# Order only: earlier copies of weight groups, hidden products ahead of the last pair's residue

## The chip, the cores and the metric

The kernel runs on 8 NeuronCores of one Trainium2 chip, four on each of two dies. Each core works on its own 512 rows of the output and no core waits for another. The metric is device time in microseconds, that of the slowest core.

## What is computed

One transformer block after the post-layernorm scheme: attention with one head over 4 sequences of 1024 tokens and 128 features, then a mixture of 64 experts with a shared expert.

```python
Q = x @ W1 + b1;  K = x @ W2 + b2;  V = x @ W3 + b3
attn = softmax(einsum('bse,bte->bst', Q, K) / sqrt(128))
x = layernorm(x + einsum('bst,bte->bse', attn, V) @ W4 + b4)

scores = sigmoid(x @ gate_w.T)             # 64 experts, 8 groups
# 4 best groups by the sum of their 2 best, 8 best experts in them
w = scores[chosen] / sum * 2.5
for e in range(64):                        # F = 64
    y += w[:, e] * ((silu(x @ We_gate[e]) * (x @ We_up[e])) @ We_down[e])
y += (silu(x @ Ws_gate) * (x @ Ws_up)) @ Ws_down
x = layernorm(x + y)
```

## The kernel before, in words

Core c takes half of sequence c // 2 as queries and all of it as keys and values. Matrices that need more than one pass of TensorE are split into a high part in a reduced format and a residue (x - high), and a product is three matmuls: high x high, low x high, high x low (`split3`, lines 232 to 234). So every operand costs a copy, on ScalarE (line 689), and a subtraction for the residue, on VectorE for activations (line 1162) and on GpSimd for weights (line 850).

The experts are taken two at a time, side by side in the 128 partitions: 32 pairs q = 1 to 32, and q = 0 is the shared expert. Two pairs share a weight group g = (q - 1) // 2, loaded in one transfer of 384 KB. Twelve groups are loaded at the start; groups 12 to 15 follow later in the places of groups 0 to 3 (`load_group`), once the down products of those are done. Every pair runs through all engines:

- TensorE: `gate(q)` into a bank of PSUM, `up(q)` into another.
- ScalarE: `silu(q)` from the gate's bank (line 777), `split_group(g)`, the copy of a weight group, and `split_hidden(q)`, the high part of the hidden product (both line 689).
- GpSimd: `rest_of_group(g)`, the residue of a group, and `weigh(q)`, silu(q) times the routing weights of the two experts (line 897), for two pairs of three and for all from 27 on.
- VectorE: `hidden(q)`, the product with the up part, in PSUM (line 1153; for every third pair `gate(q)` on line 1143 and then `hidden(q)` on line 1157), and `rest_of_hidden(q)`, its residue (line 1162), after ScalarE's high part.
- TensorE: `down(q)`, which adds to one bank over all pairs.
- SP: from pair 5 on the routing weights of each pair are read back from memory, broadcast over the partitions, two transfers of 128 KB a pair (`load_spread`, line 377), into one of 8 slots. Pairs 1 to 4 get them by a matmul with a chooser (`spread(q)`).

There are semaphores between the engines and no scheduler: the order on each engine is the order in which the code is written, by hand and by a few tables. `LOADS_BEHIND` says behind which pair's broadcasts SP issues a late group load, `REST_BEHIND` behind which pair's place GpSimd makes the next group's residue, `split_after` in which step of its loop ScalarE copies a group, `TURNED_AT` before which gate TensorE turns the routing weights. In its loop TensorE takes `up(q)`, `gate(q + 8)`, `down(q - 4)`. `up(q)` may overwrite its bank after the residue of pair q - 4, `up_bank_free`. `gate(q + 8)` waits for the residue of its weight group.

## Time and profile before

| | us |
|---|---|
| median of 3 runs | 137.56 (136.86 to 138.11) |
| the profiled execution | 136.62 |
| its span on the slowest core, 7 | 134.8 |
| spans of the other cores | 133.0 to 134.6 |
| TensorE busy in the span | 111.5 (83%) |
| VectorE, ScalarE, GpSimd busy | 85.6, 72.7, 67.3 |

The span runs from the first to the last instruction of a core. PE is TensorE (PEld its weight loads), DVE VectorE, ACT ScalarE, POOL GpSimd, SP the engine that issues the transfers. In a row of windows there stand, for one stretch of time, the busy microseconds and (number of instructions) of PE, PEld, DVE, ACT and POOL, then the clock granted to TensorE as a share of 2.4 GHz, the busy share of the DMA engines and what they moved in GB/s. In rows in order of time there stand start, duration, engine, line, operation and, in brackets, the idle time before it and what ended it. Matmuls are pipelined: the distance of their starts is their cost, not their duration. The rows are of core 7 where no other is named.

### The profile page before, as it was taken

The numbers are of one execution on the slowest core, as the hardware profiler recorded it, in microseconds if no ns is written. First come the engines' busy times: TensorE is split into PE (matmuls) and PEld (weight loads), VectorE is DVE, ScalarE is ACT, GpSimd is POOL, SyncE is SP. The second block draws the span as 40 slices with busy tenths as digits, with TensorE's granted clock in tenths as the row PEclk, the third lists the DMA queues.
The fourth block names the chain that finished last, engine by engine and source line by source line (L and its number), as shares of the span: only waits on it lengthen the run. The fifth ranks groups of instructions, "written<-read, shape, count | busy, mean of one in ns | idle before, by whom it ended". The sixth has DMA issues, their size and how long they took to land.

```text
span 134.8 us, 1722 instructions; the slowest of 8 cores (133.0 to 134.8 us)
## 1 busy us (share of the span) xinstructions
PE 111.5 (83%) x515; PEld 84.6 (63%) x515; DVE 85.6 (64%) x228; ACT 72.7 (54%) x132; POOL 67.3 (50%) x53
## 2 busy tenths in 40 slices
PE   6697999989999999749939864999699998687570
PEld 2595899957867756528637542776567875454360
DVE  1266998658988985726704265546767676766883
ACT  4166899942599885433405056537576633133353
POOL 0037830899005499800091906295999999300000
PEclk9999999999999999995995999599999999999996
DMA  4999994000000025879962026524161613000002
GB/s 124 210 269 293 325 331 184 0 5 0 0 0 0 5 47 205 185 205 230 244 206 83 0 80 185 153 74 142 35 205 38 199 52 133 0 0 0 0 0 78
DMA packets 7737, 15.25 MB, mean 113 GB/s; under 512 B 1264, under 2 KB 1648, under 8 KB 7728
## 3 DMA queue, kind: packets, MB, share of 16 engines
q1 hardware_dynamic: 7728, 15.15, 38.3%
q8 instruction: 4, 0.07, 0.2%
q14 instruction: 5, 0.04, 0.1%
HBM read 14.75 MB, written 0.39 MB: 112 GB/s over the span
## 4 chain that ended last, share of the span: by engine, by line
issue 27%; DVE 24%; POOL 19%; PE 15%; ACT 9%; DMA 3%; SPq 0%; DVEq 0%; POOLq 0%
POOL w_lo L850 8%; ACT hid_hi L689 8%; DVE ps L1153 7%; POOL act_g L897 6%; POOL gated L892 4%; DMA x_tok<-x 3%; PE ps L471 3%; PE ps L232 3%; PE ps L234 2%; DVE ps L1157 2%; PE ps L233 2%; DVE ps L1143 2%; PE ps L481 2%; POOL rstd L854 1%; DVE hid_lo L1162 1%
## 5 line engine op out<-in xcount | busy, mean ns | idle before, releaser
L689 ACT ACTIVATE hid_hi<-ps 128x512 fp32r<-128x512 f32 (+2 forms) x36 | 20.9, 585 | 40.5 <-DVE ps L1153 27.1
L850 POOL TENSOR_TENSOR w_lo<-w_raw,shared_room 128x768 fp32r<-128x768 f32 x12 | 21.9, 1831 | 30.5 <-ACT shared_room L689 22.5
L1162 DVE TENSOR_TENSOR hid_lo<-ps,hid_hi 128x512 fp32r<-128x512 f32 x31 | 21.4, 691 | 21.1 <-ACT hid_hi L689 21.1
L232 PE MATMUL ps<-x1T_hi,shared_room 128*128 128x512 f32 (+1 forms) x49 | 22.2, 453 | 11.5 <-DVE hid_lo L1162 6.2
L234 PE MATMUL ps<-x1T_hi,w_lo 128*128 128x512 f32 (+1 forms) x69 | 27.4, 396 | 0.0
L897 POOL TENSOR_TENSOR act_g<-act_g,w_spread 128x512 f32<-128x512 f32 x20 | 25.4, 1292 | 0.2 <-DMA w_spread<-w_scratch 0.2
L232 PEld LDWEIGHTS ps<-x1T_hi,shared_room 128*128 128x128 f32 x49 | 9.9, 202 | 19.5 <-DVE hid_lo L1162 10.1
L233 PE MATMUL ps<-x1T_lo,shared_room 128*128 128x512 f32 (+1 forms) x49 | 20.4, 416 | 0.0
L1153 DVE TENSOR_TENSOR ps<-act_g,ps 128x512 f32<-128x512 f32 x19 | 13.1, 687 | 10.3 <-POOL act_g L897 10.3
L777 ACT ACTIVATE act_g<-ps 128x512 f32<-128x512 f32 x28 | 16.5, 597 | 4.5 <-PE ps L234 4.0
L234 PEld LDWEIGHTS ps<-x1T_hi,w_lo 128*128 128x128 f32 x69 | 13.8, 200 | 2.9
L234 PE MATMUL ps<-hid_hi,w_lo 128*128 128x512 f32 x31 | 12.6, 407 | 0.0
L232 PE MATMUL ps<-hid_hi,shared_room 128*128 128x512 f32 x23 | 9.6, 418 | 2.3 <-DVE hid_lo L1162 2.3
L233 PEld LDWEIGHTS ps<-x1T_lo,shared_room 128*128 128x128 f32 x49 | 10.1, 206 | 1.6
L850 POOL TENSOR_TENSOR w_lo<-w_raw,w_hi 128x768 fp32r<-128x768 f32 x4 | 7.3, 1847 | 5.8 <-ACT w_hi L689 5.8
L689 ACT ACTIVATE shared_room<-w_raw 128x768 fp32r<-128x768 f32 x12 | 9.9, 845 | 0.0
L233 PE MATMUL ps<-hid_lo,shared_room 128*128 128x512 f32 x23 | 9.3, 404 | 0.0
L232 PE MATMUL ps<-x1T_hi,w_hi 128*128 128x512 f32 (+1 forms) x20 | 7.3, 365 | 0.2 <-ACT gated L689 0.2
L850 POOL TENSOR_TENSOR shared_room<-x_tok,shared_room 128x512 fp32r<-128x512 f32 x2 | 2.6, 1281 | 9.3 <-ACT shared_room L689 9.3
L234 PEld LDWEIGHTS ps<-hid_hi,w_lo 128*128 128x128 f32 x31 | 6.2, 199 | 1.5
L232 PEld LDWEIGHTS ps<-hid_hi,shared_room 128*128 128x128 f32 x23 | 4.3, 188 | 4.4 <-DVE hid_lo L1162 3.6
L233 PE MATMUL ps<-x1T_lo,w_hi 128*128 128x512 f32 (+1 forms) x20 | 7.0, 350 | 0.0
(185 smaller groups left out, 217.4 us busy)
## 6 DMA issues: line engine op xcount, KB each, us to landing
w_spread<-w_scratch SPq DMA_DIRECT2D x56, 128.0 KB, 3.0
w_raw<-w_pairs SPq DMA_DIRECT2D x16, 384.0 KB, 9.8
x_tok<-x SPq DMA_DIRECT2D x2, 256.0 KB, 4.7
then<-then_in SPq DMA_DIRECT2D x1, 384.0 KB, 5.9
out<-x_tok SPq DMA_DIRECT2D x2, 128.0 KB, 1.7
first<-first_in SPq DMA_DIRECT2D x1, 194.0 KB, 2.4
w_scratch<-w_rows SPq DMA_DIRECT2D x1, 128.0 KB, 2.3
```

Source lines behind the costliest of these rows:

```text
L232: nc.tensor.matmul(to, lhs[0], rhs[0], start=start, stop=False)
L233: nc.tensor.matmul(to, lhs[0], rhs[1], start=False, stop=False)
L234: return nc.tensor.matmul(to, lhs[1], rhs[0], start=False, stop=stop)
L471: mm = nc.tensor.transpose(cols(TURN[j] + h, t), probs[:, j, k * P:(k + 1) * P], ident)
L481: nc.tensor.matmul(ps[:, PV[j], 0:2 * P], xv_hi[:, k, :], pT[j][:, k, :, :].rearrange("p s d -> p (s d)"), start=(k == 0), stop=False)
L689: return nc.scalar.activation(to, of, ACT.Copy, **more)
L777: nc.scalar.activation(silu_of(q), ps[:, gate_bank(q), :], ACT.Silu).then_inc(sem["silu_sb"], 1)
L850: return nc.gpsimd.tensor_tensor(to, a, hi.bitcast(F32), ALU.subtract)
L892: nc.gpsimd.tensor_tensor(gated_slot(q), silu_of(q), up_of(q), ALU.mult).then_inc(sem["gated_pool"], 1)
L897: nc.gpsimd.tensor_tensor(silu_of(q), silu_of(q), w_spread[:, spread_slot(q), :], ALU.mult).then_inc(sem["weighted_sb"], 1)
L1153: v.tensor_tensor(hidden_of(q), silu_of(q), hidden_of(q), ALU.mult).then_inc(sem["hid_sb"], 1)
L1162: v.tensor_tensor(to, hidden_of(q), hid_hi[units(q), hid_slot(q), :].bitcast(F32), ALU.subtract).then_inc(sem["hid_lo_sb"], 1)
```

## The change

Five orders are changed, nothing is computed otherwise. On ScalarE the high parts of pairs 0 to 5 and the copies of groups 9 and on move ahead of silus. On VectorE `hidden(q)` comes ahead of `rest_of_hidden(q - 1)`. On TensorE `spread(3)` moves ahead of gate(13), up(7) behind down(1), the turn of the routing weights behind gate(12), and in the attention stage the transposes of the other half of x ahead of `queries(1)`. SP issues the late group loads behind pairs 9, 12, 17 and 20. GpSimd makes the residues of groups 9 to 15 behind other pairs. A third and a fourth bank serve for `spread`, and some waits on banks name another pair for that.

```diff
-LOADS_BEHIND = (12, 14, 16, 19)
-REST_BEHIND = (7, 9, 12, 13, 16, 19, 22)
+LOADS_BEHIND = (9, 12, 17, 20)
+REST_BEHIND = (9, 10, 13, 16, 19, 22, 24)
...
-        SPREAD = (4, 7)
-        LATE_UP = (3, 1, 5, 4)
+        SPREAD = (4, 7, 5, 7)
+        LATE_UP = (3, 1, 4, 5)
...
             queries(0)
-            queries(1)
             pe.wait_ge(sem["x_other_in"], 16)
             turn_x(range(4, KT))
+            queries(1)
...
             shared_down()
-            up(7)
+            spread(3)
             gate(13)
             gate(14)
             down(1)
-            spread(3)
+            up(7)
             down(2)
...
+            split_hidden(0)
             silu(12)
-            split_hidden(0)
             split_group(7)
-            split_hidden(1)
+            for q in range(1, 4):
+                split_hidden(q)
+            silu(13)
             split_group(8)
-            silu(13)
-            split_hidden(2)
             silu(14)
-            split_hidden(3)
+            split_group(9)
             silu(15)
             split_hidden(4)
+            split_hidden(5)
             silu(16)
-            split_hidden(5)
-            for q in range(6, 9):
-                split_hidden(q)
+            split_hidden(6)
+            split_hidden(7)
+            split_group(10)
+            split_hidden(8)
...
             query_lo(0)
-            query_lo(1)
             shifts(range(2, 4))
...
             turned_x_lo(3, half(xT_lo, 1), ps[:, X_TURN[2], :], half(xT_hi, 1))
+            query_lo(1)
...
             for q in range(6, LAST):
-                rest_of_hidden(q - 1)
                 if not weighted_on_pool(q):
                     gate(q)
                 hidden(q)
+                rest_of_hidden(q - 1)
...
-TURNED_AT = 12
+TURNED_AT = 13
...
-    return {9: 9, 10: 10, 11: 12, 12: 14, 13: 16, 14: 18, 15: 20}[g]
+    return {11: 9, 12: 11, 13: 13, 14: 16, 15: 18}[g]
```

ScalarE from the copy of group 7 on, before. `hid_hi` rows are `split_hidden`, `act_g` rows are silus, `shared_room<-w_raw` rows are copies of a weight group, whose number stands in the wait (`w_in7` for group 7):

```order
L689 ACTIVATE shared_room<-w_raw 128x768 [waits w_in7]
L689 ACTIVATE hid_hi<-ps 128x512 [waits hid_sb]
L689 ACTIVATE shared_room<-w_raw 128x768 [waits w_in8]
L777 ACTIVATE act_g<-ps 128x512 [waits gate_ps]
L689 ACTIVATE hid_hi<-ps 128x512 [waits hid_sb]
L777 ACTIVATE act_g<-ps 128x512 [waits gate_ps]
L689 ACTIVATE hid_hi<-ps 128x512 [waits hid_sb]
L777 ACTIVATE act_g<-ps 128x512 [waits gate_ps]
L689 ACTIVATE hid_hi<-ps 128x512 [waits hid_sb]
L777 ACTIVATE act_g<-ps 128x512 [waits gate_ps]
L689 ACTIVATE hid_hi<-ps 128x512 [waits dn_ps,hid_sb] x4
```

The same place on ScalarE in the changed kernel:

```order
L687 ACTIVATE shared_room<-w_raw 128x768 [waits w_in7]
L687 ACTIVATE hid_hi<-ps 128x512 [waits hid_sb] x3
L779 ACTIVATE act_g<-ps 128x512 [waits gate_ps]
L687 ACTIVATE shared_room<-w_raw 128x768 [waits w_in8]
L779 ACTIVATE act_g<-ps 128x512 [waits gate_ps]
L687 ACTIVATE shared_room<-w_raw 128x768 [waits w_in9]
L779 ACTIVATE act_g<-ps 128x512 [waits gate_ps]
L687 ACTIVATE hid_hi<-ps 128x512 [waits hid_sb]
L687 ACTIVATE hid_hi<-ps 128x512 [waits dn_ps,hid_sb]
L779 ACTIVATE act_g<-ps 128x512 [waits gate_ps]
L687 ACTIVATE hid_hi<-ps 128x512 [waits dn_ps,hid_sb] x2
L687 ACTIVATE shared_room<-w_raw 128x768 [waits w_in10]
```

The high parts of pairs 1 to 3 are in one piece, that of pair 5 is ahead of silu(16), the last silu here, and groups 9 and 10 are copied here, which before came in the loop, behind silu(17) and silu(18).

GpSimd before, from the residue of group 12 on. `act_g` rows are weighings, and the wait names the slot of the pair's broadcast (`spread_in5` is pair 18 here, `spread_in3` pair 24):

```order
L850 TENSOR_TENSOR w_lo_49<-w_raw,shared_room 128x768 [waits w_hi_sb]
L897 TENSOR_TENSOR act_g<-act_g,w_spread 128x512 [waits spread_in5,silu_sb]
L897 TENSOR_TENSOR act_g<-act_g,w_spread 128x512 [waits spread_in6,silu_sb]
L850 TENSOR_TENSOR w_lo_49<-w_raw,shared_room 128x768 [waits w_hi_sb]
L897 TENSOR_TENSOR act_g<-act_g,w_spread 128x512 [waits spread_in0,silu_sb]
L897 TENSOR_TENSOR act_g<-act_g,w_spread 128x512 [waits spread_in1,silu_sb]
L850 TENSOR_TENSOR w_lo_49<-w_raw,shared_room 128x768 [waits w_hi_sb]
L897 TENSOR_TENSOR act_g<-act_g,w_spread 128x512 [waits spread_in3,silu_sb]
L915 TENSOR_TENSOR x1<-x1T_hi,x1T_lo 128x512 [waits x1T_lo_sb]
```

GpSimd in the changed kernel:

```order
L901 TENSOR_TENSOR act_g<-act_g,w_spread 128x512 [waits spread_in5,silu_sb]
L901 TENSOR_TENSOR act_g<-act_g,w_spread 128x512 [waits spread_in6,silu_sb]
L854 TENSOR_TENSOR w_lo_49<-w_raw,shared_room 128x768 [waits w_hi_sb]
L901 TENSOR_TENSOR act_g<-act_g,w_spread 128x512 [waits spread_in0,silu_sb]
L901 TENSOR_TENSOR act_g<-act_g,w_spread 128x512 [waits spread_in1,silu_sb]
L854 TENSOR_TENSOR w_lo_49<-w_raw,shared_room 128x768 [waits w_hi_sb]
L901 TENSOR_TENSOR act_g<-act_g,w_spread 128x512 [waits spread_in3,silu_sb]
L854 TENSOR_TENSOR w_lo_49<-w_raw,shared_room 128x768 [waits w_hi_sb]
L919 TENSOR_TENSOR x1<-x1T_hi,x1T_lo 128x512 [waits x1T_lo_sb]
```

Behind the weighings of pairs 18 and 19 stands now the residue of group 13, before that of group 14; behind 21 and 22 now 14, before 15; and 15 is behind pair 24. Each residue is one to three pairs later among the weighings than before.

## Rows read from the trace of the kernel before

**Rows 1.** Spans and mean granted clock of two cores

```profile
core 4: 133.0 us, clock 0.980
...
core 7: 134.8 us, clock 0.953
```

**Rows 2.** Windows of core 7, the dense stretch and the expert stretch

```profile
12.00:49.00 37.00, 35.85 (x226) 29.70 (x224) 30.51 (x114) 28.63 (x54) 20.59 (x17) 1.00 0.29 93
49.40:128.10 78.70, 63.90 (x237) 45.80 (x237) 46.11 (x73) 34.80 (x62) 43.76 (x31) 0.93 0.39 114
```

**Rows 3.** TensorE in order of time, at the first long wait

```profile
58.09 0.40 PE L233 MATMUL ps<-x1T_lo,shared_room 128*128 128x512 f32 x1
58.32 0.39 PE L234 MATMUL ps<-x1T_hi,w_lo 128*128 128x512 f32 x1
60.61 0.78 PE L232 MATMUL ps<-x1T_hi,shared_room 128*128 128x512 f32 x1 [1.90 <-DVE hid_lo L1162]
61.19 0.63 PE L233 MATMUL ps<-x1T_lo,shared_room 128*128 128x512 f32 x1
61.62 0.63 PE L234 MATMUL ps<-x1T_hi,w_lo 128*128 128x512 f32 x1
```

**Rows 4.** Who waited for whom: us in total, times, longest us

```profile
POOL w_lo L850 <- ACT shared_room L689: 22.5, 6, 11.1
...
PE ps L232 <- DVE hid_lo L1162: 9.6, 13, 1.9
...
PE ps L232 <- POOL w_lo L850: 5.2, 4, 2.2
```

**Rows 5.** ScalarE in order of time

```profile
58.75 0.60 ACT L777 ACTIVATE act_g<-ps 128x512 f32<-128x512 f32 x1 [2.73 <-PE ps L234]
59.24 0.59 ACT L689 ACTIVATE hid_hi<-ps 128x512 fp32r<-128x512 f32 x1
...
66.81 0.85 ACT L689 ACTIVATE shared_room<-w_raw 128x768 fp32r<-128x768 f32 x1
```

**Rows 6.** The page, parts 5 and 6: residues, weighings, broadcasts

```profile
L850 POOL TENSOR_TENSOR w_lo<-w_raw,shared_room 128x768 fp32r<-128x768 f32 x12 | 21.9, 1831 | 30.5 <-ACT shared_room L689 22.5
...
L897 POOL TENSOR_TENSOR act_g<-act_g,w_spread 128x512 f32<-128x512 f32 x20 | 25.4, 1292 | 0.2 <-DMA w_spread<-w_scratch 0.2
...
w_spread<-w_scratch SPq DMA_DIRECT2D x56, 128.0 KB, 3.0
```

**Rows 7.** The chain that ended last, one pair of its last third

```profile
117.40 0.70 DVE ps L1153
...
118.12 0.61 ACT hid_hi L689
...
118.75 0.03 DVE hid_lo L1162
...
119.36 0.70 DVE ps L1153
```

**Rows 8.** Windows: core 4 twice, then core 7 twice

```profile
50.00:62.00 12.00, 9.06 (x33) 6.34 (x32) 6.46 (x10) 4.91 (x9) 4.92 (x4) 0.90 0.70 172
62.00:70.00 8.00, 5.75 (x23) 4.33 (x22) 3.37 (x5) 1.97 (x4) 3.05 (x2) 0.94 0.96 240
...
50.00:62.00 12.00, 9.06 (x34) 6.45 (x33) 6.39 (x11) 5.58 (x10) 6.64 (x5) 0.94 0.71 190
62.00:70.00 8.00, 5.75 (x21) 4.28 (x20) 3.80 (x6) 2.42 (x4) 2.27 (x2) 0.87 0.94 255
```

**Rows 9.** First broadcasts issued: core 4, then core 7

```profile
47.34 10.06 SPq L377 DMA_DIRECT2D w_spread<-w_scratch  x16
...
49.17 9.19 SPq L377 DMA_DIRECT2D w_spread<-w_scratch  x15
```

**Rows 10.** VectorE in order of time, in the attention stage

```profile
9.00 1.06 DVE L943 SCALAR_TENSOR_TENSOR shared_room<-ps,a_bias,shared_room 128x256 fp32r<-128x256 f32 x2 [0.77 <-ACT shared_room L717]
...
10.65 0.68 DVE L933 TENSOR_TENSOR shared_room<-ps,shared_room 128x512 fp32r<-128x512 f32 x1
```

More of the change, by code:

```diff
@@ L188, in block_kernel @@
         KEPT_UP = (1, 3)
-        SPREAD = (4, 7)
-        LATE_UP = (3, 1, 5, 4)
+        SPREAD = (4, 7, 5, 7)
+        LATE_UP = (3, 1, 4, 5)
         WT_BANK = 7
         SUM = 6
-        LAST_UP = (4, 2)
+        LAST_UP = (5, 2)
         Y_TURN = (0, 7, 1, 3)
@@ L338, in up_bank_free @@
                 return sem["up_sb"], {3: 1, 4: 2, 5: 4, 6: 3}[q]
-            return rest_done({7: 0, 8: 3}.get(q, q - 4))
+            return rest_done({7: 1, 8: 3}.get(q, q - 4))
         def spread_bank(q):
-            return SPREAD[(q - 1) % 2]
+            return SPREAD[q - 1]
         def hidden_of(q):
@@ L631, in spread @@
                 else:
-                    pe.wait_ge(*rest_done(q - 2))
+                    pe.wait_ge(*rest_done({3: 0, 4: 2}[q]))
                 nc.tensor.matmul(hidden_of(q), choose(q), wT[:, :], start=True, stop=True).then_inc(sem["spread_ps"], 1)
@@ L653, in _ @@
             turn_weights()
-            for q in range(TURNED_AT, 13):
-                gate(q)
             up(5)
@@ L714, in _, with queries @@
             act.wait_ge(sem["a_bias_sb"], 1)
-            for c in range(2):
+            def queries(c):
                 act.wait_ge(sem["a_ps"], c + 1)
                 nc.scalar.activation(part(aT_hi, c), ps[:, A_BANK[c], 0:2 * P], ACT.Identity, bias=a_bias[:, 0:1]).then_inc(sem["a_hi_sb"], 1)
+            queries(0)
             turned_x(3, half(xT_hi, 1), ps[:, X_TURN[2], :])
+            queries(1)
             values(1)
@@ L822, in _ @@
                     silu(q + LEAD)
-                for g in range(9, NG):
+                for g in range(11, NG):
                     if split_after(g) == q:
@@ L1180, in _ @@
             hidden(1)
-            gate(5)
             hidden(2)
+            hidden(3)
             rest_of_hidden(1)
             rest_of_hidden(2)
-            hidden(3)
+            rest_of_hidden(3)
+            gate(5)
             hidden(4)
-            rest_of_hidden(3)
             rest_of_hidden(4)
```

## The prediction, made before the changed kernel was run

> **What bounds the kernel now.** I read the spans of the cores first, then busy time by stretch, the list of waits, and last the order of time on each engine in the expert stage.
>
> The slowest core is core 7 with 134.8 us; core 4 has 133.0 [rows 1]. The reported time of that execution is 136.62, so 1.8 us lie around the span; the median of the three runs is 137.56, 0.9 more.
>
> The stages fall apart into two. From 12 to 49 us TensorE is busy 35.85 of 37.00 us at granted clock 1.00. From 49.4 (the end of `shared_down`) to 128.1 (the last pair's down product) it is busy 63.90 of 78.70 at 0.93 [rows 2]. So the slack is in the second stretch, and there I count what TensorE has to do: 20 gates (pairs 13 to 32), 26 ups (7 to 32), 31 downs, each three matmuls of 512 columns, and 2 chooser products, together 233. (The row counts 237, since the last up is cut in halves and one matmul of `shared_down` reaches in.) At full clock one follows another after 0.23 us (58.09 to 58.32) [rows 3]; I use 0.233, since such rows alternate between 0.23 and 0.24. 233 x 0.233 = 54.3 us. The stretch takes 78.7, so 24.4 us are lost.
>
> Where: TensorE waits for VectorE's residue 9.6 us in 13 places and for GpSimd's weight residue 5.2 us in 4 [rows 4]; each wait costs a quarter of a microsecond more in draining and restarting, 17 x 0.27 = 4.6; and the granted clock falls to 1.2 GHz three times, after such waits, for about 8 matmuls each at 0.43 apart (61.19 to 61.62) instead of 0.23 [rows 3]: 3 x 8 x 0.20 = 4.8. Sum 24.2, which accounts for the loss.
>
> What makes each wait is an order, not an amount of work:
> - TensorE issues nothing between 58.32 + 0.23 and 60.61 [rows 3]. It is to do up(9), whose bank is free after the residue of pair 5. ScalarE's copy of hidden 5 stands behind silu(16), which waits 2.73 us for gate(16); the copy follows at 59.24 [rows 5]. The hidden product was long there.
> - GpSimd waits 22.5 us in 6 places for ScalarE's copies of weight groups, 11.1 in one [rows 4]. The copy of group 9 stands behind silu(17) and starts at 66.81 [rows 5], though the group was one of the twelve loaded at the start. GpSimd then needs 1.83 us for the group's residue, and 1.29 for each weighing [rows 6].
> - In the last third VectorE is a chain: hidden 0.70, ScalarE's copy 0.61, the residue for 119.36 - 118.75 = 0.61, then the next hidden, one pair in 119.36 - 117.40 = 1.96 us [rows 7], where TensorE needs 6 matmuls, 1.40, once no gates are left.
>
> **The change, part by part.** It adds and removes nothing: each engine has the same instructions. So no term is a duration, all are waits.
>
> *Hidden ahead of the last residue.* In VectorE's loop, hidden(q) comes before rest(q-1), so ScalarE's copy of q-1 runs beside hidden(q). The chain of 1.96 becomes two instructions of 0.60 (the distance of a residue's start to that of the hidden behind it, which waits for nothing else [rows 7]). A pair costs VectorE 1.2, with the gate product of every third pair 1.4 to 1.5. TensorE's 2.09 with gates, 1.40 without, becomes the bound. TensorE then waits only in the first pairs.
>
> *Copies ahead of silus, group copies early.* Copies 1 to 3 are ahead of silu(13), copies 4 and 5 ahead of silu(16), and group 9 is copied right behind silu(14). ScalarE per pair: 2 x 0.49 (58.75 to 59.24 [rows 5]) and half a group copy of 0.98, 1.5 us, below 2.09. What stays open at the start: down(1) waits for hidden 1, 2, 3 and rest 1; down(4) for the chain through spread(4), hidden, copy and rest; up(9) for rest(5). Each of those chains is 0.70 + 0.61 + 0.7 long against 1.4 to 1.9 of matmuls in front of it, so about 0.5 us remain at each, with the restart 2.0 in all. Bounds: 0, and 3 if each keeps a whole microsecond.
>
> *GpSimd.* Its amount: from 54.1 us 20 weighings of 1.29, 7 residues of 1.83 and one sum, 40 us, so it could be done at 94, ahead of TensorE (104). But every group's residue is now behind a later weighing (group 14 behind pair 22's, where the last gates of the loop, 29 on, wait for it). A weighing waits for its broadcast row pair. That is what is late next, and it is the term with the widest bounds.
>
> *Broadcasts and loads.* SP issues the 56 broadcasts in order, and now four group loads earlier among them (behind pairs 9, 12, 17, 20). The first of those waits for down(2), the second for down(4); both are done before SP comes there, so nobody waits. Before pair 22's broadcasts land, 18 pairs x 262 KB = 4.72 MB and 4 x 393 KB = 1.57 MB have to move. While SP issues broadcasts without a pause (50 to 62 us) core 7 moves 190 GB/s and core 4 172; with three group loads among them (62 to 70 us) 255 and 240 [rows 8]. I take the first rate for the broadcasts and the second for the loads. The first broadcast is issued at 49.17 on core 7, 47.34 on core 4 [rows 9], and I add 2.1 for its flight (3.0 from issue to landing [rows 6], of which 0.7 to 0.9 is one transfer at these rates). Core 7: 49.2 + 24.8 + 6.2 + 2.1 = 82.3. Core 4: 47.3 + 27.4 + 6.5 + 2.1 = 83.3. When they are wanted: up(9) at 49.44 + 32 x 0.233 + 1.9 = 58.8, up(21) 12 pairs of 2.10 later at 84.0, gate(29) at 84.7, less 1.9 for the residue and 1.3 for the weighing: 81.5 on core 7, 79.7 on core 4, which runs 1.8 ahead throughout. So pair 22 is 0.8 late on core 7 and 3.6 late on core 4. Bounds: 0, if the loads overlap better; and 6.3, if core 4 moves all 6.29 MB at its lower rate: 47.3 + 36.6 + 2.1 = 86.0. That eight cores keep the memory busy for 35 us on end is in no row, and it could be slower still; at 150 GB/s, an eighth less, pair 22 lands at 91.3, 11.6 late. I take 3.6, from the row with the same mixture of transfers.
>
> The Trainium skill ("HBM Reference", section Specifications) gives each core of a pair about 358 GB/s. By that no broadcast would be late and the sum would be the one of core 7 without this term. The rows stand well below it, and they decide.
>
> *The clock.* Three half-clock stretches become at most one, behind the short waits at 50 to 59 us: 1.6 us or 0. It does not add to late broadcasts, which only wait less then.
>
> *Attention stage.* The transposes of the other half of x go ahead of queries(1), ahead of three matmuls, and VectorE's second query residue, half of 1.06, goes behind the split of that half, which starts at 10.65 [rows 10] and releases the scores. Gain 0.5, bounds 0 and 0.7 (those three matmuls at 0.23); TensorE is dense behind it, so it carries through. Turning the routing weights one gate later costs 0 to 0.3 us; VectorE is busy with other products, and I take 0.
>
> **Sum.** Core 7: 134.8 - 24.4 + 2.0 - 0.5 + 1.6 (clock, larger than 0.8) = 113.5. Core 4, which loses the same between its own ends: 133.0 - 24.4 + 2.0 - 0.5 = 110.1, and 3.6 makes 113.7. With 1.8 around it 115.5 against the profiled execution, with 0.9 to the median 116.4. Forecast: 116.4 us. A difference under 1% (1.4 us) could not be told from none.
>
> **The rivals.**
> 1. *The broadcasts bound the expert stage.* For it: the DMA engines would work without a pause from 49 to 90 us, and residues now queue behind weighings. Against it: a pair needs 1.4 to 1.5 us of transfer against 2.1 of matmuls. Price: the bound above and beyond, 119 to 125.
> 2. *The clock falls short in the dense stretch.* If TensorE is granted a mean of 0.93, as over the whole second stretch now [rows 2], its 54.3 us cost 54.3 x 0.07 / 0.93 = 4.1 more, and a deeper cut would cost more in proportion: 118 to 129. Against it: 1.00 from 12 to 49 us with TensorE all but dense [rows 2]. The Trainium skill ("TensorE: Matmul & The Clock Gate", Part 1) has a peak-current limit at 13/16 of the clock once three cores of a die run dense matmuls; by it these matmuls would cost 12.5 us more, 127 to 129 in all. The stretch from 12 to 49 should show it by that rule, and does not.
> 3. *Slower than before.* If the granted clock fell to 1.2 GHz as soon as TensorE is dense for long, each matmul would cost 0.20 more. It decides from (134.8 - 113.5) / 0.20 = 106 of the 233 matmuls on; with all of them at half clock the time is 116 + 46 = 162. For it: half-clock stretches exist at 60 to 88 us. Against it: each follows a wait, and waits go away.
> 4. *The order does only part.* Group copies come early, but residues sit behind later weighings, so TensorE's waits on GpSimd stay and only the VectorE and ScalarE waits go (9.6 + 13 x 0.27 and one clock stretch, 15 us): 122 to 128.
>
> **How the numbers follow.** Forecast with its bounds (112.5 to 119) 0.72; under 112.5 0.02; broadcasts as bound (119 to 125) 0.14; cases 2 and 4 beyond the forecast (122 to 134) 0.08; no difference 0.02; slower 0.02. The low end is 111.9 without late broadcasts or clock loss, + 1.8, less another microsecond of early gaps; the high end takes in the 6.3 of the lower rate (110.1 + 6.3 + 2.7 = 119.1) and most of the way to 150 GB/s (110.1 + 11.6 + 2.7 = 124.4). Range 112.5 to 123; outside it are about 0.14. Faster 0.96, same 0.02, slower 0.02.
>
> **What would show it.** Right: TensorE busy over 95% from 59 us on with starts 0.23 apart; the wait of GpSimd on ScalarE under 5 us; in the last third a pair in 1.4 us; no more than one half-clock stretch. The DMA term: a few waits of TensorE on GpSimd's residue at gates 27 to 31, and GpSimd waiting for broadcasts. Wrong: if TensorE's waits sit on VectorE in the loop, the VectorE step is wrong; if TensorE's matmuls lie wider than 0.23 apart with no wait between, the clock is.

## The result, and the profile after

The changed kernel takes 114.08 us (113.64 to 115.23 in 4 executions), the kernel before, beside it on the same chip, 137.51 (136.86 to 138.11 in 4). The ratio is 0.831, interval 0.824 to 0.838. The forecast was 116.4. On two other chips, in the experiments below, the same kernel took 122.8 and 122.7, because there many cores were granted a lower clock, most of them from 15 to 17 us on. So there are two questions: what made the gain, and what takes 8.6 us of it back elsewhere. The mean clock of a core in one execution was either 0.94 or more, or 0.79 to 0.84 (three cores of all lay between); wherever I compare sizes of waits or spans, only cores of the first kind stand against each other.

First the profiled execution of the result, 113.93 us. Its slowest core is now core 1; the answer on the cores:

```profile
core 1: 112.2 us, clock 1.000
...
core 4: 110.5 us, clock 0.989
...
core 7: 110.0 us, clock 0.988
```

The page, slowest core (busy tenths in 40 slices, the chain that ended last, the groups that answer to [rows 6]):

```profile
PE   5999999999989999999889999999888999999950
PEclk9999999999999999999999999999999999999999
...
PE 50%; DMA 15%; SPq 11%; POOL 11%; DVE 4%; issue 4%; ACT 3%; POOLq 0%; DVEq 0%
...
L901 POOL TENSOR_TENSOR act_g<-act_g,w_spread 128x512 f32<-128x512 f32 x20 | 25.6, 1299 | 5.8 <-DMA w_spread<-w_scratch 5.8
...
L854 POOL TENSOR_TENSOR w_lo<-w_raw,shared_room 128x768 fp32r<-128x768 f32 x12 | 22.2, 1847 | 8.5 <-DVE masked L1077 8.0
...
w_spread<-w_scratch SPq DMA_DIRECT2D x56, 128.0 KB, 5.4
```

GpSimd's idle time ahead of its residues fell from 30.5 to 8.5 us, and the 22.5 us behind ScalarE's copies [rows 4, 6] are no longer in it. Its weighings wait 5.8 us for broadcasts instead of 0.2, and a broadcast is 5.4 us from issue to landing instead of 3.0: the transfers did come late, as forecast. The chain that ended last passes through SP's queue and the transfers for a quarter of its length (DMA 15%, SPq 11%), but that is not what they cost: TensorE's own gaps, below, put it at 1.25 us on this core.

The windows of core 1 (columns as before) and its list of waits for the expert stretch:

```profile
48.10:104.50 56.40, 54.62 (x233) 42.94 (x233) 44.74 (x73) 35.13 (x62) 43.87 (x31) 1.00 0.67 159
50.00:62.00 12.00, 11.15 (x46) 8.44 (x47) 9.45 (x15) 8.38 (x16) 8.79 (x7) 1.00 0.85 201
62.00:70.00 8.00, 8.00 (x36) 6.49 (x35) 6.27 (x11) 6.81 (x12) 7.27 (x6) 1.00 1.02 249
70.00:90.00 20.00, 19.07 (x82) 14.91 (x81) 14.07 (x22) 11.44 (x20) 18.45 (x14) 1.00 0.86 198
```

```profile
POOL act_g L901 <- DMA w_spread<-w_scratch: 5.8, 7, 1.7
...
PE ps L232 <- POOL w_lo L854: 0.9, 2, 0.6
...
PE ps L232 <- DVE hid_lo L1166: 0.8, 2, 0.5
...
POOL w_lo L854 <- ACT shared_room L687: 0.5, 1, 0.5
```

The stretch from the end of `shared_down` (48.10) to the end of the last down product (105.44, below) is 57.3 us long; on core 7 before it was 78.7 [rows 2]. TensorE waits 0.8 us for VectorE instead of 9.6, 0.9 for GpSimd instead of 5.2, and GpSimd 0.5 for ScalarE instead of 22.5 [rows 4]. The granted clock is 1.00 where it was 0.93.

TensorE's rows on core 1 where it still loses time, and the last pair:

```profile
54.34 0.40 PE L234 MATMUL ps<-x1T_hi,w_lo 128*128 128x512 f32 x1
55.24 0.50 PE L232 MATMUL ps<-hid_hi,w_hi 128*128 128x512 f32 x1 [0.50 <-DVE hid_lo L1166]
...
56.50 0.39 PE L234 MATMUL ps<-x1T_hi,w_lo 128*128 128x512 f32 x1
57.20 0.50 PE L232 MATMUL ps<-x1T_hi,shared_room 128*128 128x512 f32 x1 [0.31 <-DVE hid_lo L1166]
...
78.67 0.39 PE L234 MATMUL ps<-x1T_hi,w_lo 128*128 128x512 f32 x1
79.35 0.50 PE L232 MATMUL ps<-x1T_hi,shared_room 128*128 128x512 f32 x1 [0.29 <-POOL w_lo L854]
...
83.38 0.39 PE L234 MATMUL ps<-x1T_hi,w_lo 128*128 128x512 f32 x1
84.41 0.50 PE L232 MATMUL ps<-x1T_hi,shared_room 128*128 128x512 f32 x1 [0.64 <-POOL w_lo L854]
...
95.65 0.40 PE L232 MATMUL ps<-hid_hi,shared_room 128*128 128x512 f32 x1
...
97.05 0.40 PE L232 MATMUL ps<-hid_hi,shared_room 128*128 128x512 f32 x1
...
105.44 0.22 PE L232 MATMUL ps<-shared_room,hid_hi 128*128 128x128 f32 x1
```

From one start to the next is 0.23 where nothing is missing. The distances of 0.90 and 0.70 (down(4) and up(9), for VectorE's residue) and of 0.68 and 1.03 (gates 27 and 29, for GpSimd's) are 0.67, 0.47, 0.45 and 0.80 too long, and the matmul of down(1) at 50.05 starts 0.45 behind the one before it, 0.22 too long. The early gaps come to 1.4 us, the late ones to 1.25. Behind each of the five the next start is 0.33 away instead of 0.23, which adds 0.1 each. None is followed by matmuls 0.43 apart, as at 61.19 before [rows 3]. A pair near the end takes 97.05 - 95.65 = 1.40, where it took 1.96 [rows 7].

### The profile page after: what moved, and what is told of

It is laid out like the page before. It is cut to its first block, busy times and chain, and to the rows that moved or that the text cites. A ratio compares the mean times of both kernels' runs of the same rounds, so it can differ in the third digit from the quotient of the medians.

```text
span 112.2 us, 1722 instructions; the slowest of 8 cores (110.0 to 112.2 us)
## 1 busy us (share of the span) xinstructions
PE 103.8 (93%) x515; PEld 82.7 (74%) x515; DVE 84.5 (75%) x228; ACT 73.2 (65%) x132; POOL 67.6 (60%) x53
## 4 chain that ended last, share of the span: by engine, by line
PE 50%; DMA 15%; SPq 11%; POOL 11%; DVE 4%; issue 4%; ACT 3%; POOLq 0%; DVEq 0%
DMA w_spread<-w_scratch 13%; PE ps L232 12%; PE ps L234 11%; PE ps L233 11%; SPq L377 10%; POOL w_lo L854 5%; POOL act_g L901 4%; PE ps L471 3%; PE ps L409 2%; PE ps L481 2%; DMA w_scratch<-w_rows 2%; PE ps L402 2%; POOL rstd L858 1%; ACT L779 1%; SPq L371 1%
## 5 line engine op out<-in xcount | busy, mean ns | idle before, releaser
L234 PE MATMUL ps<-x1T_hi,w_lo 128*128 128x512 f32 (+1 forms) x69 | 26.1, 378 | 0.0
L232 PE MATMUL ps<-x1T_hi,shared_room 128*128 128x512 f32 (+1 forms) x49 | 19.5, 398 | 1.3 <-POOL w_lo L854 0.9
L233 PE MATMUL ps<-x1T_lo,shared_room 128*128 128x512 f32 (+1 forms) x49 | 19.1, 390 | 0.0
L1157 DVE TENSOR_TENSOR ps<-act_g,ps 128x512 f32<-128x512 f32 x19 | 13.1, 692 | 5.8 <-PE ps L234 3.7
L234 PEld LDWEIGHTS ps<-x1T_hi,w_lo 128*128 128x128 f32 x69 | 12.9, 188 | 2.6
L232 PEld LDWEIGHTS ps<-x1T_hi,shared_room 128*128 128x128 f32 x49 | 9.2, 188 | 4.9 <-POOL w_lo L854 1.8
L233 PEld LDWEIGHTS ps<-x1T_lo,shared_room 128*128 128x128 f32 x49 | 9.2, 189 | 2.0
L232 PE MATMUL ps<-hid_hi,shared_room 128*128 128x512 f32 x23 | 9.1, 394 | 0.0
L1147 DVE TENSOR_TENSOR ps<-act_g,ps 128x512 f32<-128x512 f32 x8 | 5.5, 691 | 2.3 <-PE ps L234 2.2
```

What stands on the lines that cost most here:

```text
L232: nc.tensor.matmul(to, lhs[0], rhs[0], start=start, stop=False)
L233: nc.tensor.matmul(to, lhs[0], rhs[1], start=False, stop=False)
L234: return nc.tensor.matmul(to, lhs[1], rhs[0], start=False, stop=stop)
L1147: v.tensor_tensor(hidden_of(q), silu_of(q), hidden_of(q), ALU.mult).then_inc(sem["late_gated_sb"], 1)
L1157: v.tensor_tensor(hidden_of(q), silu_of(q), hidden_of(q), ALU.mult).then_inc(sem["hid_sb"], 1)
```

## The experiments

Each ran with the kernel before beside it, and kernels of one set on one chip. The whole is in this table; a count is of cores over all timed executions, and cores of one execution are not independent of each other. "Full" is the median span of the cores whose mean clock was 0.94 or more, "low" that of the cores below 0.87, with their number out of all.

| kernel | chip | time, median (range) | full | low, count |
|---|---|---|---|---|
| before | second | 138.81 (136.34 to 141.21) | 133.7 | 137.0, 18 of 88 |
| VectorE's loop alone | second | 131.26 (125.46 to 131.91) | 122.8 | 129.5, 8 of 40 |
| all but VectorE's loop | second | 127.16 (126.08 to 127.91) | 121.1 | 124.3, 40 of 48 |
| group tables of before | second | 130.88 (130.34 to 131.39) | 121.4 | 128.3, 34 of 40 |
| residue table of before | second | 122.59 (122.50 to 123.82) | 111.0 | 120.0, 44 of 56 |
| before | third | 138.29 (137.81 to 140.46) | 133.9 | 138.1, 4 of 56 |
| the change | third | 122.81 (122.00 to 122.90) | 110.9 | 120.2, 38 of 48 |
| its attention order undone | third | 114.51 (113.94 to 122.25) | 111.3 | 120.3, 2 of 32 |
| attention order alone | third | 141.00 (140.78 to 141.35) | 133.8 | 138.2, 26 of 32 |
| broadcasts of half width | third | 122.30 (121.80 to 123.35) | 111.0 | 120.1, 18 of 32 |
| before | fourth | 140.39 (137.13 to 141.46) | 133.4 | 137.9, 14 of 56 |
| the change | fourth | 122.73 (122.55 to 123.33) | 110.9 | 120.4, 28 of 32 |
| TensorE's attention order kept | fourth | 115.29 (114.98 to 122.57) | 111.7 | 120.6, 2 of 40 |
| the copies' attention order kept | fourth | 122.86 (121.93 to 122.96) | 111.2 | 120.0, 20 of 40 |
| attention order and residue table undone | fourth | 122.59 (113.40 to 122.88) | 110.9 | 120.3, 10 of 32 |

The chip of the result is the first; there the change had 0 of 32 cores low and a full span of 111.1.

### 1. VectorE's loop alone

The kernel before with this:

```diff
             for q in range(6, LAST):
-                rest_of_hidden(q - 1)
                 if not weighted_on_pool(q):
                     gate(q)
                 hidden(q)
+                rest_of_hidden(q - 1)
```

> Kernel before with one edit: in VectorE's loop hidden(q) comes ahead of rest_of_hidden(q-1). Everything else stays. Theory A (the prediction's: VectorE's order and the group copies each hold back a part of the time, and neither is enough alone): the last third runs at 1.4 us a pair instead of 1.96, some 4.5 us, and some of the waits for the residue before that go, the waits of TensorE on GpSimd's group residues stay: 124 to 131 us. Rival B (the group copies behind silus carry the change; VectorE's order matters in the last third alone): 132 to 134. Rival C (VectorE's order carries it): under 121.

The median, 131.26, lies just above theory A's range because one pair of cores was low in four of five executions; the one without took 125.46, inside it. Full cores go from 133.7 to 122.8 us. Of the 22.6 us between before (133.7) and the change (111.1) this is 10.9, nearly half. The waits on core 5 say what is left:

```profile
ACT hid_hi L689 <- DVE ps L1153: 19.9, 13, 4.0
POOL w_lo L850 <- ACT shared_room L689: 18.8, 5, 8.4
DVE ps L1153 <- POOL act_g L897: 16.3, 5, 4.5
...
PE ps L232 <- DVE hid_lo L1162: 8.3, 6, 3.4
```

TensorE still waits 8.3 us "for VectorE", but in 6 places instead of 13 and up to 3.4 at once. Read upwards, the rows are one chain: TensorE waits for the residue, ScalarE's high part for VectorE's product, VectorE 16.3 us for GpSimd's weighing, and GpSimd 18.8 for ScalarE's copies of weight groups. The wait that ends last was named VectorE in both cases; its cause lay three engines back.

### 2. All but VectorE's loop

The changed kernel with the loop of before:

```diff
             for q in range(6, LAST):
+                rest_of_hidden(q - 1)
                 if not weighted_on_pool(q):
                     gate(q)
                 hidden(q)
-                rest_of_hidden(q - 1)
```

> Changed kernel with VectorE's loop as before: rest_of_hidden(q-1) ahead of hidden(q), all other orders as changed. Theory A: VectorE is a chain of 1.96 us a pair for pairs without a gate product and 2.7 for those with one, a mean of 2.2, from pair 6 to the end: 26 x 2.2 = 57 us against TensorE's 54 in the loop, and the last third has nothing to hide it: 121 to 127 us. Rival B: under 119. Rival C: over 130.

Theory A, though 127.16 is just outside its range: every execution had low cores. Full cores: 121.1, so 10.0 above the change. What is put back is the loop alone; ahead of it VectorE keeps the changed kernel's order for pairs 1 to 5. Core 2, waits:

```profile
DVE hid_lo L1166 <- ACT hid_hi L687: 18.7, 28, 1.0
...
POOL act_g L901 <- DMA w_spread<-w_scratch: 9.9, 8, 3.0
...
PE ps L232 <- DVE hid_lo L1166: 6.5, 12, 1.0
```

The residue waits for its copy in 28 pairs, 0.67 each, and its rows on VectorE are the chain of [rows 7] again:

```profile
96.59 0.69 DVE L1166 TENSOR_TENSOR hid_lo<-ps,hid_hi 128x512 fp32r<-128x512 f32 x1 [0.66 <-ACT hid_hi L687]
...
98.55 0.69 DVE L1166 TENSOR_TENSOR hid_lo<-ps,hid_hi 128x512 fp32r<-128x512 f32 x1 [0.67 <-ACT hid_hi L687]
```

One pair in 98.55 - 96.59 = 1.96. The loop is worth 10.9 on the kernel before and 10.0 on top of the rest; the rest is worth 133.7 - 121.1 = 12.6 without it and 11.7 on top of it. Two nearly independent halves.

### 3. The group tables of before

The changed kernel with the old places of the group copies on ScalarE, of the late loads and of GpSimd's residues:

```diff
-LOADS_BEHIND = (9, 12, 17, 20)
-REST_BEHIND = (9, 10, 13, 16, 19, 22, 24)
+LOADS_BEHIND = (12, 14, 16, 19)
+REST_BEHIND = (7, 9, 12, 13, 16, 19, 22)
...
             silu(14)
-            split_group(9)
...
-            split_group(10)
             split_hidden(8)
...
-                for g in range(11, NG):
+                for g in range(9, NG):
...
-    return {11: 9, 12: 11, 13: 13, 14: 16, 15: 18}[g]
+    return {9: 9, 10: 10, 11: 12, 12: 14, 13: 16, 14: 18, 15: 20}[g]
```

> Changed kernel with the weight groups as before: ScalarE copies groups 9 and on in its loop, GpSimd's residues and SP's late loads behind the old pairs. VectorE's loop and the high parts ahead of silus as changed. Theory A: TensorE waits again for the residues of groups 9 to 15 at gates 19, 21, 23 and on, 5 to 10 us in all: 119 to 126 us, and half-clock stretches come back behind these waits. Rival D (once VectorE and ScalarE run ahead, the old group places are early enough): under 116.

Full cores (only 6 of 40 here): 121.4, inside theory A's range, where the time of 130.88 is not, again by low cores. That is 10.3 above the change and only 1.4 below experiment 1. So of the half that VectorE's loop leaves, the group tables are nearly all; what else the change has (high parts ahead of silus, TensorE's order, the attention stage) is together worth that 1.4. GpSimd of core 4 in order of time:

```profile
62.07 1.82 POOL L852 TENSOR_TENSOR w_lo<-w_raw,shared_room 128x768 fp32r<-128x768 f32 x1 [4.66 <-ACT shared_room L687]
63.84 1.30 POOL L899 TENSOR_TENSOR act_g<-act_g,w_spread 128x512 f32<-128x512 f32 x1
...
67.87 1.82 POOL L852 TENSOR_TENSOR w_lo<-w_raw,shared_room 128x768 fp32r<-128x768 f32 x1 [2.73 <-ACT shared_room L687]
...
75.56 1.83 POOL L852 TENSOR_TENSOR w_lo<-w_raw,shared_room 128x768 fp32r<-128x768 f32 x1 [3.43 <-ACT shared_room L687]
```

Each residue waits for a copy, and the weighings queue behind it. A late copy costs through the weighings of pairs that have nothing to do with its group. The copies themselves were not late for want of their loads: on none of the eight cores is there a row of ScalarE waiting for the load of one of these groups.

### 4. The residue table of before

```diff
-REST_BEHIND = (9, 10, 13, 16, 19, 22, 24)
+REST_BEHIND = (7, 9, 12, 13, 16, 19, 22)
```

> Changed kernel with one table back: GpSimd makes the group residues behind the pairs of before, (7, 9, 12, 13, 16, 19, 22), one to three pairs sooner, while ScalarE's copies stay early. Theory (the DMA term): in the changed kernel the residues of groups 13 and 14 wait behind weighings that wait for broadcasts, and TensorE waits for them 0.9 us on the slowest core; with the residue ahead of those weighings these waits go, 0.5 to 1.5 us faster than the changed kernel, ratio to before 0.820 to 0.828. Rival: the weighings, now later, hold up VectorE instead, and the time is the same or up to 1 us longer.

The time of 122.59 can't answer this, since low cores set it in every execution. The median full core doesn't either: 111.0 against 110.9 to 111.1. But the theory was about the slowest core, and there the profiles agree with it. TensorE waits for nothing of GpSimd; on core 1 its one row from `down(1)` on is

```profile
PE ps L232 <- DVE hid_lo L1166: 0.8, 2, 0.5
```

From the end of `shared_down` to the last down product takes 55.9 us on each of the 12 full cores of the profiles with this table (4 here, 8 in experiment 10). With the change's table it takes 56.05 to 57.34 on 15 of 30 full cores (the result and experiments 5, 6 and 9) and 55.9 on the others. So the change's later residues gain nothing and cost half of the cores 0.1 to 1.4 us, behind weighings that wait for broadcasts; on the chip of the result such a core was the slowest. Of experiment 3's 10.3 us the residues' places carry none, which leaves ScalarE's copies and SP's loads. No run parts these two; the rows there name the copies.

The profile of this run shows the clock most plainly. Its cores:

```profile
core 0: 110.1 us, clock 1.000
...
core 2: 120.1 us, clock 0.837
...
core 4: 110.9 us, clock 0.992
...
core 6: 120.6 us, clock 0.837
```

The cores with odd numbers stand like their neighbours (1 and 5 at 110.8 and 110.2, 3 and 7 at 120.7 and 120.5). Cores fall in pairs, here one pair of each die, and each low core is 10 us behind. In all executions of all experiments no pair is split, and one low pair is enough to set the time. In the table the share of low cores follows the kernel: VectorE's loop alone 8 of 40, the three kernels with the new attention stage 118 of 144. That asked for the next set.

### 5. The change again

> The changed kernel itself, beside the next three. In the kernels with one part undone, cores whose granted clock stayed at 0.99 spanned 110 to 121 us, and others on the same chip fell to 0.81 of full clock near 16 us and kept it to the end. Theory A, the fall belongs to how dense the whole kernel keeps TensorE: cores either at 110 to 112 us and clock 0.98 or above, or at about 120.5 us and 0.83, the time 114 or 122.5. Theory B, the fall belonged only to kernels with a part undone: all cores at 110 to 112 and a time of 114 again.

Unchanged kernel, another chip: 122.81 us, ratio 0.8889 (0.885 to 0.893); 38 of 48 cores low. The full ones span 110.9, against 111.1 on the first chip. The numbers are those of theory A, so the fall belongs to the unchanged kernel too. Its cause, how dense the whole kernel is, is not shown by that, and the next two experiments speak against it.

### 6. The attention order undone

```diff
             queries(0)
+            queries(1)
             pe.wait_ge(sem["x_other_in"], 16)
             turn_x(range(4, KT))
-            queries(1)
...
             queries(0)
-            turned_x(3, half(xT_hi, 1), ps[:, X_TURN[2], :])
             queries(1)
+            turned_x(3, half(xT_hi, 1), ps[:, X_TURN[2], :])
...
             query_lo(0)
+            query_lo(1)
...
-            query_lo(1)
```

> The attention stage has the order of the kernel before, the expert stage that of the change. By the prediction's term undoing it costs 0.5 us on cores at full clock: 110.5 to 112.5 there. Theory A, the new order of the attention stage brings TensorE's matmuls closer together ahead of 16 us and so brings on the fall of the granted clock: with it undone most cores keep 0.95 or more, as in the kernel before and with VectorE's loop alone, and the time is 113.5 to 116 where the changed kernel shows 122. Theory B, the fall has nothing to do with that order: the same share of cores at 0.83 and 120 to 121 us as in the changed kernel, time 122 to 123.

114.51 us, ratio 0.8272 (0.822 to 0.833): on this chip 7% faster than the change, since only 2 of 32 cores fall, one pair in one execution of four. On full cores it costs 0.4 (111.3 against 110.9). Theory A: the expert stage here is as dense as the change's.

### 7. The attention order alone

The kernel before with the reverse of that diff.

> The kernel before with only the new order of the attention stage. By the prediction's term: 0.5 us less on cores at full clock, 132.5 to 134 instead of 133 to 134.5. Theory A, this order brings on the fall of the clock: in the dense stretch from 12 to 49 us most cores run at 0.81, their span grows by 3 us, and the kernel is 1 to 3 us slower than before. Theory B: a time within 1 us of before, with the same share of cores at a lower clock as in before.

141.00 us, ratio 1.0207 (1.017 to 1.025): all four executions (140.78 to 141.35) are slower than all seven of before beside them (137.81 to 140.46), with 26 of 32 cores low. The full cores span 133.8 against 133.9, so the order gains nothing measurable there. Theory A: the fall comes without the new order of the expert stage.

### 8. Broadcasts of half width

The changed kernel, where each broadcast moves 64 KB; the second 256 tokens are weighted with the first 256 tokens' weights.

```diff
-                    sp.dma_start(w_spread[k * F:(k + 1) * F, spread_slot(q), :],
-                                 w_scratch[2 * (q - 1) + k:2 * (q - 1) + k + 1, :].to_broadcast([F, HALF]))
+                    sp.dma_start(w_spread[k * F:(k + 1) * F, spread_slot(q), 0:256],
+                                 w_scratch[2 * (q - 1) + k:2 * (q - 1) + k + 1, 0:256].to_broadcast([F, 256]))
```

> The changed kernel with the broadcast routing weights of half the width: each of the 56 broadcasts moves 64 KB instead of 128 KB and the second 256 tokens of a row are weighted with the first 256 tokens' weights, so the output is another. Theory A, the late broadcasts cost what the trace after shows, 0.9 us of waits on GpSimd's residue with 0.5 for restarts, on the worst core: these waits go, undisturbed cores span 110.0 to 110.8, and the time falls by 0.5 to 1.5 us. Theory B, the prediction's 3.6 us are there but hidden in another wait: a fall of 2.5 us or more. Theory C, the transfers cost nothing: within 0.3 us.

Full cores 111.0 against 110.9. On core 1, the longest of the full cores in the profile, the waits are:

```profile
POOL act_g L907 <- DMA w_spread<-w_scratch: 3.6, 6, 1.1
...
PE ps L232 <- DVE hid_lo L1172: 0.8, 2, 0.5
```

The row of TensorE waiting for GpSimd's residue is gone; GpSimd still waits, in slack. The stretch of experiment 4 takes 55.9 us on all four full cores of this profile, as with the residues' old places. (Core 1 spans 112.9 because it comes to the stretch at 50.3 us, 2 us behind the others.) So half the bytes take away the up to 1.4 us of those cores that waited, and nothing of the median core: theory C for that one, A for the others. The time, set by low cores, shows neither.

### 9. The change a third time, and its attention order in two parts

> The changed kernel once more, beside kernels that take its attention stage apart. Theory A, its order of the attention stage brings on the fall of the granted clock: half or more of the cores at 0.83 and 119.5 to 121 us, time 122 to 123, as on the second occasion. Theory B, chips differ and the order matters only on some: all cores at 0.98 or above and 114, as on the first.

122.73 us, 28 of 32 cores low. With TensorE's order kept, and ScalarE's and VectorE's (the second and third piece of the diff of experiment 6) undone:

> Of the attention stage's new order only TensorE's is kept (the transposes of the other half of x ahead of queries(1)); ScalarE and VectorE have the order of before. Theory A1, it is TensorE's order that brings on the fall: as many cores at 0.83 as in the changed kernel beside it, time about 122. Theory A2, it is the earlier split of that half on ScalarE and VectorE, which lets the scores follow without a gap: few cores fall, 113.5 to 115.5.

115.29 us, 2 of 40 cores low (one execution of five). With TensorE's order undone (its first piece) and the copies' kept:

> The reverse: TensorE's attention order is that of before, ScalarE and VectorE keep the new one. Theory A1: few cores fall, 113.5 to 115.5. Theory A2: as many cores at 0.83 as in the changed kernel, about 122. If both parts are needed, neither this kernel nor the one with TensorE's order alone falls.

122.86 us, 20 of 40 low, some in each of the five executions. Theory A2 in the main: the order of ScalarE and VectorE brings on the fall without TensorE's, and TensorE's without theirs hardly does. But 20 of 40 is not as many as the 28 of 32 with both, so TensorE's may add to it. What the orders do stands in the rows of TensorE on core 7. First with the copies' old order (TensorE's order kept):

```profile
9.43 0.63 PE L234 MATMUL ps<-shared_room 128*128 128x512 f32 x1
11.11 0.50 PE L232 MATMUL ps<-shared_room 128*128 128x512 f32 x1 [1.05 <-DVE shared_room L937]
```

Then with the copies' new order (the copies' alone):

```profile
8.66 0.40 PE L234 MATMUL ps<-shared_room 128*128 128x512 f32 x1
9.37 0.50 PE L232 MATMUL ps<-shared_room 128*128 128x512 f32 x1 [0.30 <-DVE shared_room L937]
```

TensorE's dense run of scores starts after a wait of 0.30 instead of 1.05 us, and at 9.37 instead of 11.11. Over all eight cores the starts are 9.08 to 10.41 instead of 9.45 to 11.11. But neither the wait nor the start says which core falls. With the copies' order alone core 6 fell and core 5, earlier and after a shorter wait, did not:

```profile
9.63 0.50 PE L232 MATMUL ps<-shared_room 128*128 128x512 f32 x1 [0.72 <-DVE shared_room L937]
...
9.08 0.50 PE L232 MATMUL ps<-shared_room 128*128 128x512 f32 x1 [0.31 <-DVE shared_room L937]
```

And on the first chip the change started its scores at 8.94 to 10.16 us on all eight cores, after waits of 0.31 us or less, and none fell.

The fall itself, in windows of the third run of the change, core 7, and its matmul starts later:

```profile
12.00:14.00 2.00, 2.00 (x13) 1.70 (x12) 1.78 (x4) 2.00 (x4) 2.00 (x2) 1.00 1.03 321
14.00:16.00 2.00, 2.00 (x18) 1.89 (x16) 1.06 (x2) 2.00 (x6) 1.86 (x3) 0.93 1.04 320
16.00:20.00 4.00, 3.68 (x28) 3.46 (x27) 3.29 (x7) 4.00 (x9) 0.58 (x1) 0.81 0.98 320
```

```profile
79.70 0.43 PE L232 MATMUL ps<-x1T_hi,shared_room 128*128 128x512 f32 x1
...
82.86 0.43 PE L232 MATMUL ps<-hid_hi,shared_room 128*128 128x512 f32 x1
```

12 matmuls in 3.16 us: 0.263 apart instead of 0.232. In the profiles of all experiments 38 of 40 low cores fall between 15.0 and 17.1 us. The other two are a pair of this run: core 4 at 10.3 us, and core 5 at 4.6:

```profile
4.00:5.00 1.00, 1.00 (x8) 0.99 (x7) 0.08 (x1) 0.28 (x1) 0.00 (x0) 0.94 0.52 97
```

Core 5's first scores start at 9.04, so its fall can't come from how they start.

### 10. Attention order and residue table undone

> The version that the runs so far point to: the changed kernel with the attention stage of before, where few cores fell, and GpSimd's residues behind the pairs of before, which cost nothing on cores at full clock (110.0 to 111.4 us) and left TensorE no wait on GpSimd. Expected 113.5 to 114.5 with no more than a tenth of the cores at 0.83, and no wait of TensorE on GpSimd from 60 us on. If the residues behind later weighings are what keeps TensorE fed, it is 1 us slower than that.

The expectation failed: one execution at 113.40, the fastest of all, three at 122.5 to 122.9, and 10 of 32 cores low where a tenth was expected. Undoing the order makes the fall rarer than in the change beside it (28 of 32 cores) and doesn't prevent it; the kernel with only TensorE's new order had fewer (2 of 40). With so few executions each, the true shares of these kernels are known only roughly. TensorE has no wait on GpSimd in core 1's list, as expected, and full cores span 110.9, as in the change with the new attention order: on full cores that order is worth nothing here.

## Why the prediction was right, and where not

On the chip of the result the forecast was 2.3 us too high, and its mechanism held for the gain; one term was mis-sized, and what it said of the clock failed on the other chips.

- **Where the 24.4 us were lost**: right. The stretch fell by 21.4, from 78.7 on core 7 to 57.3 on core 1, and 57.3 is 54.3 of matmuls, 2.6 of gaps and five times 0.1 for the slow start behind each gap.
- **VectorE's step**: right. 1.40 a pair at the end, and TensorE as the bound (54.62 busy of 56.40).
- **The early gaps**: 2.0 forecast with the restarts, 1.7 measured with them, at the three places that were named.
- **Broadcasts and loads**: the right mechanism, the term mis-sized. Forecast was 3.6 on core 4 and 0.8 on core 7; measured were 0 on both and 1.25 on core 1 (1.4 with the restarts). I had taken core 4's 172 GB/s of before for 50 to 62 us as a rate of the memory. But in that window before, the DMA engines were busy for 0.70 of the time [rows 8], and after they moved 207 GB/s on core 4 with 0.92, and 270 instead of 240 in the window with loads. The low rate was not that of transfers that could go no faster. GpSimd weighs pairs 21 and 22 on core 4 from 77.62 us on, and I had pair 22's weights landing at 83.3. With the measured rates (4.72 MB at 207 GB/s, 1.57 at 270) the same sum gives 47.9 + 22.8 + 5.8 + 2.1 = 78.6, an estimate; GpSimd came to pair 22 at 78.9 and did not wait. Halving the bytes changed no median core.
- **The clock stretch of 1.6 us**: none was left (clock 1.00 from 48.10 to 104.50), and the waits that could have brought one are 0.3 to 0.6 long, not 1.9.
- **Attention stage**: 0.5 forecast; 0.4, 0.1 and 0 measured on full cores (experiments 6, 7 and 10).
- **The residues' later places**: the prediction saw that they would queue behind waiting weighings, but named no gain for them. There is none (experiment 4), and that part of the change is a small loss.

Of the 2.3 us missed, 1.5 are span (113.7 against 112.2) and 0.8 is what lies around it (2.7 against 114.08 - 112.2 = 1.9). Core 4, on which the sum stood, came out at 110.5, 3.2 below it. The 3.6 of the broadcasts did not come, and the stretch was another 0.4 shorter (55.9 against 78.7 - 24.4 + 2.0 = 56.3). Against that, core 4 came to the stretch 0.2 later than before (47.88 against 47.67) instead of the 0.5 sooner that the attention stage was to give. Core 1 set the time instead, with 1.4 of the broadcasts. That the forecast came so close is partly luck: the late broadcasts hit other cores than forecast, and less than half as hard.

**Rival 2 fell on the first chip and came true on the two others.** The step that failed is "Against it: 1.00 from 12 to 49 us with TensorE all but dense", and with it "The stretch from 12 to 49 should show it by that rule, and does not". I took one chip's trace of one execution as a sign that the clock is never cut in this kernel. The kernel before does show a cut on other chips, on 36 of 200 cores (8 cores in each of 25 executions); and the attention edit, to which I gave 0.5 us and no risk, raises the share. Its price too was off: 12.5 us by the ratio of the clocks, 9.3 to 9.5 measured (120.2 and 120.4 against 110.9). The matmuls come 0.263 instead of 0.232 apart, 0.031 more and not 0.054. Over 233 of them that would be 7.2 us; the stretch takes 62.5 on a low core against 55.9, 6.6 more, and the rest arises ahead of it but for 0.3 behind. The range, 112.5 to 123, holds the times of all three chips, but for two of them by luck: its upper part was there for slow broadcasts, not for the clock.

The Trainium skill ("TensorE: Matmul & The Clock Gate", Part 1) says that the limit takes a whole die to 13/16 after a third core on it has gone dense. The level agrees: 0.81 in the window from 16 us. The extent does not: in experiment 4 two cores of each die are low and two at 0.99 or more to the end, beside each other. Here the measurement decides.

Rivals 1, 3 and 4 did not occur. Of rival 4's waits on GpSimd's residues 0.9 us in two places were left on the slowest core, for another reason, the broadcasts.

**Shown** is: each half of the gain by itself and undone, that the residues' later places gain nothing, and that the attention order raises the share of low cores, put in and taken out. **Not shown** is how it does so. An earlier start of the scores after a shorter wait goes with it between the kernels of experiment 9, but not between the cores of one kernel; one core fell ahead of its scores, and kernels with the old order fall sometimes. Nor is it shown why the first chip had no low core in 32, why experiment 10 had more of them than experiment 6, and by a run of its own whether ScalarE's copies or SP's loads carry experiment 3; the waits there name the copies.

## What to carry to other kernels

Follow a wait back through every engine before crediting the one that is named: here VectorE's residue ended the waits, and by the waits half the loss sat in ScalarE's copies, three engines back. When all cores run dense, time a change on more than one chip and count the cores whose granted clock fell: an edit that wins at most 0.4 us on a full-clock core can cost 8 by making the fall likelier. Look at the spread over the cores too, since the slowest sets the time: the residues' places changed no median and cost single cores up to 1.4 us. A rate read from a stage with idle transfer engines is a lower bound of what they can do, not the limit.

## What the runs showed of the hardware

- The granted clock of a low core fell to 0.81, on 38 of the 40 such cores in the profiles between 15.0 and 17.1 us, on two at 4.6 and 10.3, and did not come back to full. Low cores come in pairs (0 and 1, 2 and 3, ...), on either die, beside pairs at full clock; in 704 core spans (8 in each of 88 executions) no pair is split.
- At 0.81, 512-column matmuls are 0.263 apart instead of 0.232: 13% more, where the ratio of the clocks would give 23%.
- Of three chips with the same kernel, one showed no low core (32), the others 38 of 48 and 28 of 32.
- While eight cores fetched broadcasts and groups at once (62 to 70 us), core 1 moved 249 GB/s and core 4 270; from 70 to 90 us core 1 moved 198.
